# K of the eight own tiles ahead of their V, and the last two FFN column blocks tile by tile with VectorE adds

## What was changed

In the first stage K of all eight own tiles is made in one loop, with a quarter of wv loaded at every second tile and cast by ScalarE at the other; V of the eight tiles follows the loop. The statistics now run one tile ahead of K there. The copies of the first tile's transposes stand ahead of the casts of wk. At the end, the panels n = 30 and 31 leave the loop: the first group's four tiles go through 30, then through 31, and then each tile of the second group goes through 30 and 31, with its own banks. The adds of the residual are all on VectorE, put behind the fold of the next block.

```diff
-        def cast_w(dst, k, t_l):
-            eng = "vector" if k % 2 == 0 else "scalar"
+        def cast_w(dst, k, t_l, eng):
...
         front(0)
-        t_wk = [cast_w(wk_sb, k, l_wk[k]) for k in range(4)]
+        load_x(2)
         turn(0)
-        load_x(2)
-        l_wv = [load_w(wv, k) for k in range(4)]
-        front(1)
-        load_x(3)
+        t_wk = [cast_w(wk_sb, k, l_wk[k], ("vector", "scalar")[k % 2]) for k in range(4)]
         for t in range(8, 12):
             load_cs(t)
-        k_mm(0)
-        turn(1)
-        k_rope(0)
-        front(2)
-        k_mm(1)
-        k_flip(0)
-        turn(2)
-        k_rope(1)
-        k_mm(2)
-        k_flip(1)
-        t_wv = [cast_w(wv_sb, k, l_wv[k]) for k in range(4)]
-        k_rope(2)
-        load_x(4)
-        front(3)
-        turn(3)
-        for t in range(2):
-            v_mm(t)
-            v_ev(t)
-        load_x(5)
+        t_wv = []
+        for t in range(8):
+            front(t + 1)
+            if t in (0, 2, 4, 6):
+                l_wv.append(load_w(wv, t // 2))
+            load_x(t + 3)
+            k_mm(t)
+            turn(t + 1)
+            if t >= 1:
+                k_flip(t - 1)
+            if t % 2 == 1:
+                t_wv.append(cast_w(wv_sb, t // 2, l_wv[t // 2], "scalar"))
+            k_rope(t)
...
-        for t in range(2, NT):
+        front(9)
+        load_x(11)
+        for t in range(8):
+            v_mm(t)
+            v_ev(t)
+            if t == 0:
+                k_flip(7)
+        for t in range(8, NT):
             front(t + 2)
             load_x(t + 4)
-            if t >= 3:
-                turn(t + 1)
-                k_mm(t)
-            if t >= 3:
+            turn(t + 1)
+            k_mm(t)
+            if t >= 9:
                 k_flip(t - 1)
             if 9 <= t < 17:
                 q0_flip(t - 9)
             v_mm(t)
-            if t >= 3:
-                k_rope(t)
-            if t >= 8:
-                load_cs(t + 4)
+            k_rope(t)
+            load_cs(t + 4)
             v_ev(t)
...
-            eng = "vector" if last else "gpsimd"
             for c in range(2):
...
-                p.wait(eng, t_no, t_res)
-                t_o = p.do(eng, lambda e, dc=dc, xc=xc: e.tensor_add(dc, dc, xc), "v" if last else "g")
-                p.wait("sync", t_o)
-                p.dma("sync", out[tt * 128:(tt + 1) * 128, c * 1024:(c + 1) * 1024], dc, "so")
+                rest.append((tt, c, t_no, xr_buf, t_res))
+
+        def add_out(tt, c, t_no, xr_buf, t_res):
+            dc = dacc[:, tt * 2048 + c * 1024:tt * 2048 + (c + 1) * 1024]
+            xc = xr_buf[:, c * 1024:(c + 1) * 1024]
+            p.wait("vector", t_no, t_res)
+            t_o = p.v(lambda e: e.tensor_add(dc, dc, xc))
+            p.wait("sync", t_o)
+            p.dma("sync", out[tt * 128:(tt + 1) * 128, c * 1024:(c + 1) * 1024], dc, "so")
...
-            for db in range(4):
+            for db in range(4 if qt < 3 else 2):
...
+        def block(n, gr, i, bank):
+            tk = None
+            for j in range(16):
+                tk = down(n, gr, i, j, bank)
+            fold(n, gr, i, tk, bank)
+            while rest:
+                add_out(*rest.pop(0))
+
+        for n in (30, 31):
+            for i in range(4):
+                block(n, 0, i, (n % 2, i))
+                if n == 31:
+                    last_ln(i, xr_lo[i], xr_tok[i])
+        for i in range(4):
+            block(30, 1, i, (0, i))
+            block(31, 1, i, (1, i))
+            last_ln(4 + i, stg[i], xr_tok[4 + i])
+        while rest:
+            add_out(*rest.pop(0))
```

More of the change, by code:

```diff
@@ L210, in load_w @@
             return p.dma("sync", wstg[k][:], src[:, k * 2048:(k + 1) * 2048], "sg%d" % k)
-        def cast_w(dst, k, t_l):
-            eng = "vector" if k % 2 == 0 else "scalar"
+        def cast_w(dst, k, t_l, eng):
             p.wait(eng, t_l)
-            if k % 2 == 0:
-                tok = p.v(lambda e: e.tensor_copy(dst[:, k * 2048:(k + 1) * 2048], wstg[k][:]))
+            d = dst[:, k * 2048:(k + 1) * 2048]
+            if eng == "scalar":
+                tok = p.s(lambda e: e.copy(d, wstg[k][:]))
             else:
-                tok = p.s(lambda e: e.copy(dst[:, k * 2048:(k + 1) * 2048], wstg[k][:]))
+                tok = p.do(eng, lambda e: e.tensor_copy(d, wstg[k][:]), "v" if eng == "vector" else "g")
             stg_use[k] = tok
@@ L227, in build_nc @@
         load_x(1)
+        l_wv = []
         bst_free = [None, None]
@@ L933, in up, with down, fold @@
             return tk
-        def down(n, gr, i, j):
+        def down(n, gr, i, j, bank=None):
             db = n % 8 - 4
+            hb, ib = bank or (gr, i)
             p.wait("tensor", t_sign[n, j // 4], t_hid[j, gr])
             if j == 0:
-                p.wait("tensor", acc_free[gr, i])
-            return p.mm(half[gr][:, i * 512:(i + 1) * 512],
+                p.wait("tensor", acc_free[hb, ib])
+            return p.mm(half[hb][:, ib * 512:(ib + 1) * 512],
                         hid[gr][:, j * 512 + i * 128: j * 512 + i * 128 + 128],
                         pan[n % 2][:, j * 512:(j + 1) * 512], j == 0, j == 15, sig=(j == 15))
-        def fold(n, gr, i, t_g):
+        def fold(n, gr, i, t_g, bank=None):
             qt, db = n // 8, n % 8 - 4
@@ L948, in fold @@
             lo = tt * 2048 + db * 512
+            hb, ib = bank or (gr, i)
+            acc = half[hb][:, ib * 512:(ib + 1) * 512]
             p.wait("vector", t_g)
             if qt == 0:
-                t_ = p.v(lambda e: e.tensor_copy(dacc[:, lo:lo + 512], half[gr][:, i * 512:(i + 1) * 512]))
+                t_ = p.v(lambda e: e.tensor_copy(dacc[:, lo:lo + 512], acc))
             else:
@@ L954, in fold @@
                 t_ = p.v(lambda e: e.tensor_add(
-                    dacc[:, lo:lo + 512], half[gr][:, i * 512:(i + 1) * 512], dacc[:, lo:lo + 512]))
+                    dacc[:, lo:lo + 512], acc, dacc[:, lo:lo + 512]))
             t_da[tt, db] = t_
-            acc_free[gr, i] = t_
+            acc_free[hb, ib] = t_
             if qt == 3:
@@ L964, in fold, with last_ln @@
                     bst8[:, tt * 24 + db * 6: tt * 24 + db * 6 + 6], dacc[:, lo:lo + 512]))
-        def last_ln(tt, xr_buf, t_res, last):
+        def last_ln(tt, xr_buf, t_res):
             o = tt * 8
@@ L980, in last_ln @@
             p.wait("scalar", t_nm)
-            eng = "vector" if last else "gpsimd"
             for c in range(2):
                 dc = d[:, c * 1024:(c + 1) * 1024]
-                xc = xr_buf[:, c * 1024:(c + 1) * 1024]
                 t_no = p.s(lambda e, dc=dc: e.activation(dc, dc, AF.Identity, bias=mv8[:, o + 4:o + 5],
                                                          scale=mv8[:, o + 3:o + 4]))
-                p.wait(eng, t_no, t_res)
-                t_o = p.do(eng, lambda e, dc=dc, xc=xc: e.tensor_add(dc, dc, xc), "v" if last else "g")
-                p.wait("sync", t_o)
-                p.dma("sync", out[tt * 128:(tt + 1) * 128, c * 1024:(c + 1) * 1024], dc, "so")
+                rest.append((tt, c, t_no, xr_buf, t_res))
[6 more added lines that the diff above has]
+            p.dma("sync", out[tt * 128:(tt + 1) * 128, c * 1024:(c + 1) * 1024], dc, "so")
         t_hid = {}
+        rest = []
         p.wait("tensor", *t_x2T[0:4])
@@ L1027, in build_nc @@
                 for gr in (1 - U, U):
[L1028 to L1032, removed]
-                        for i in range(4):
[L1034 to L1041, removed]
+                    t_g = [None] * 4
+                    for j in range(16):
+                        for i in range(4):
+                            t_g[i] = tk = down(n, gr, i, j)
+                    for i in range(4):
+                        fold(n, gr, i, t_g[i])
                     if db == 3:
```

## The program it belongs to

```python
# x: (2, 4096, 2048) f32, 32 query heads, 8 KV heads, head size 64, hidden 8192
def attn(x):                       # x is layer-normed
    q, k, v = x @ wq, x @ wk, x @ wv
    q, k = rope(q), rope(k)
    p = softmax(q k^T / 8)         # all 4096 positions
    return (p v) @ wo
def ffn(x):                        # x is layer-normed
    h = relu((x @ sign(up_w).T) * up_scale)
    return (h @ sign(down_w).T) * down_scale * output_scale
x = x + layernorm(attn(layernorm(x)))
x = x + layernorm(ffn(layernorm(x)))
```

## The kernel as it stood

| | |
|---|---|
| time, median of 3 | 2432.42 us (2430.66 to 2563.12) |
| the profiled execution's own time | 2430.39 us |
| its span | 2428.8 us |
| TensorE busy | 2295.6 us, 95% |
| ScalarE busy | 1530.5 us, 63% |
| VectorE busy | 798.1 us, 33% |
| GpSimd busy | 81.3 us, 3% |
| TensorE busy from 50 to 60 us | 0.07 us of 10 |
| TensorE busy from 2390 to 2400 us, and after | 9.79 us of 10, then none |
| GpSimd busy from 2390 to 2420 us | 30 us of 30 |

### Profiler output for the unedited kernel

One profiled execution on the slowest core, in us unless ns is written; L12 is line 12 of the kernel. 1 busy time (PEld: TensorE's weight loads), 2 busy tenths in 40 slices (PEclk: granted clock), 3 DMA queues, 4 the chain that ended last, 5 costly groups with the idle time before them and its releaser, 6 DMA issues.

```text
span 2428.8 us, 29968 instructions; the slowest of 8 cores (2422.3 to 2428.8 us)
## 1 busy us (share of the span) xinstructions
PE 2295.6 (95%) x11136; PEld 882.5 (36%) x11136; DVE 798.1 (33%) x1165; ACT 1530.5 (63%) x1477; POOL 81.3 (3%) x89
## 2 busy tenths in 40 slices
PE   2999999999999999999999998899999999999995
PEld 1544542222222222222222233344444444444442
DVE  4556633233332233223422444212121122112256
ACT  4635669999999999999999964322223222232224
POOL 0000000000000000000000000000000000000006
PEclk9999999999999999999999999999999999999997
DMA  8422422200000020423325644644334443344553
GB/s 248 145 91 92 146 59 47 35 1 1 1 1 1 4 32 1 74 40 62 78 48 92 119 132 146 217 171 159 139 139 156 171 159 139 139 154 169 175 196 139
DMA packets 45532, 249.98 MB, mean 103 GB/s; under 512 B 9424, under 2 KB 9424, under 8 KB 21200
## 3 DMA queue, kind: packets, MB, share of 16 engines
q1 hardware_dynamic: 34272, 211.96, 24.8%
q0 software_dynamic: 9936, 35.69, 9.2%
q10 hardware_dynamic: 1184, 0.43, 0.1%
HBM read 266.96 MB, written 16.78 MB: 117 GB/s over the span
## 4 chain that ended last, share of the span: by engine, by line
PE 82%; ACT 7%; issue 4%; DVE 4%; DMA 2%; POOL 1%; POOLq 0%; DVEq 0%; SPq 0%; ACTq 0%
PE woP L62 35%; PE pv L62 20%; PE sc L62 12%; PE fP L62 5%; ACT ex L500 4%; PE vP L62 4%; PE kP L62 3%; PE qP L62 1%; DMA wstg<-wk 1%; PE tpP L66 1%; DVE bst L257 1%; POOL dacc L988 1%; DVE nsA L524 0%; DMA sf_sb<-dns 0%; ACT dacc L985 0%
## 5 line engine op out<-in xcount | busy, mean ns | idle before, releaser
L500 ACT ACTIVATE ex<-sc,ebias 128x1024 bf16<-128x1024 f32 x1024 | 1065.9, 1128 | 9.5 <-PE sc L62 4.7
L62 PE MATMUL pv<-ex,VT 128*128 128x512 bf16 x2048 | 626.1, 385 | 6.0 <-DVE nsA L524 4.5
L784 ACT ACTIVATE pan<-stg 128x2048 bf16<-128x2048 f32 x128 | 234.3, 1897 | 614.4 <-PE woP L62 602.1
L62 PE MATMUL woP<-xn2Tb,pan 128*128 128x512 bf16 x1024 | 233.1, 381 | 7.9 <-DVE hidb L929 6.5
L62 PE MATMUL woP<-xn2Ta,pan 128*128 128x512 bf16 x1024 | 234.1, 382 | 6.6 <-DVE hida L929 5.5
L62 PE MATMUL woP<-pan,hidb 128*128 128x512 bf16 x1024 | 223.6, 379 | 0.0
L62 PE MATMUL woP<-pan,hida 128*128 128x512 bf16 x1024 | 223.6, 379 | 0.0
L62 PE MATMUL sc<-QTb,KT 64*128 64x512 bf16 x1024 | 200.1, 385 | 16.7 <-ACT ex L500 8.3
L62 PEld LDWEIGHTS pv<-ex,VT 128*128 128x128 bf16 x2048 | 119.1, 97 | 246.9 <-issue 246.9
L62 PE MATMUL sc<-QTa,KT 64*128 64x512 bf16 x1024 | 200.3, 386 | 8.8 <-ACT ex L500 1.1
L62 PEld LDWEIGHTS woP<-xn2Ta,pan 128*128 128x128 bf16 x1024 | 100.8, 99 | 129.7 <-issue 11.0
(11 more groups left out here) (103 smaller groups left out, 1729.1 us busy)
## 6 DMA issues: line engine op xcount, KB each, us to landing
stg<-upw SPq DMA_DIRECT2D x64, 1024.0 KB, 8.5
stg<-dnw SPq DMA_DIRECT2D x64, 1024.0 KB, 8.4
xb<-x SPq DMA_DIRECT2D x32, 1024.0 KB, 5.6
wo<-wo POOLq DMA_DIRECT2D x48, 512.0 KB, 6.4
out<-dacc SPq DMA_DIRECT2D x16, 512.0 KB, 2.7
wqA<-wq POOLq DMA_DIRECT2D x12, 512.0 KB, 11.8
wstg<-wk SPq DMA_DIRECT2D x4, 1024.0 KB, 19.7
wstg<-wv SPq DMA_DIRECT2D x4, 1024.0 KB, 17.0
```

Of the source, the lines that this page charges most:

```text
L62: return self.do("tensor", lambda e: e.matmul(out, lhsT, rhs, start=start, stop=stop), "t" if sig else None)
L500: t_e[s] = p.s(lambda e: e.activation(ex[s % NE][:], sc[s % 2][:], AF.Exp, bias=ebias[:], scale=0.125))
L784: t_sign[n, k] = p.s(lambda e: e.activation(pan[n % 2][:, k * 2048:(k + 1) * 2048], stg[sl][:], AF.Sign))
```

## A guess before measuring

The prediction took the start to be bound by a round through VectorE, ScalarE and TensorE, no single engine, and the end by VectorE. Its sum was 2431 + 20 - 6 = 2445 us, range 2433 to 2454.

## On the chip

The kernel needs nearly the same time, 0.47% more.

The changed kernel takes 2445.08 us (median of 20), beside 2435.03 us for the kernel before; the ratio is 1.0047, 95% interval 1.0032 to 1.0062. In some executions of either kernel the cores of one die are slowed at a lower clock; without these the medians are 2444.9 and 2432.4 us, and the ratios given here are taken from the others alone. The profiled execution's span is 2443.4 us, 14.6 us longer than the one before (2428.8 us). Predicted were 2445 us, with a range of 2433 to 2454.

The account below looks back on a forecast made before the run.

Parts of the forecast that it names:

- The round of 10.2 to 11 us a tile, and its cause: Loop over K: each tile pays the whole trip through VectorE, ScalarE and TensorE, flip behind transposes, estimated 10.2 to 11 us.
- V in 28 us, tile 9 turned near 136 us: After the loop over K: V of eight tiles follows densely, 8 x 3.45 = 28 us; tile 9 turned near 136 us.
- V had filled the gaps: First stage of the kernel before: V's work filled gaps in K's work; tile 9 was turned at 114.6 us.
- the old order had normalized one tile further ahead: First stage of the kernel before: normalization ran one tile further ahead than in the new order; no separate size given.
- Copies ahead of casts give back 1 us: Start of the kernel: copying the first tile's transposes before casting wk was to return about 1 us.
- The sum: Whole kernel: base 2431 us, plus 20 lost at the start, minus 6 gained at the end, makes 2445 us.
- The start as a whole: First stage, K then V up to the turn of tile 9: predicted to lose about 20 us.
- VectorE holds the end, which gains 6 us: End of the kernel: VectorE becomes the limit after TensorE stops near 2400 us; ending at 2422 to 2423 gains about 6 us.
- the 14 adds: End of the kernel: residual adds on VectorE, put at 1.3 us each.
- normalization, adds and store after the last scalars: End of the kernel: normalization, two adds and the last store, some 10 us after the last scalars finish near 2412 us.
- The adds' 2.5 us beside GpSimd's go away: End of the kernel: the 2.5 us each that VectorE's operations take beside GpSimd's adds was to vanish.
- its base of 2431 us: Whole kernel: the starting time to which the predicted loss and gain were applied, 2431 us.

## Review

### Why the prediction was right

The main cause of the slower time is the order inside the loop over K of the eight own tiles. There the flip (the transposition of the rotated K) of tile t-1 stands behind the transposes of tile t+1 on TensorE. These wait for statistics that VectorE takes only after the rotation of tile t-1, and VectorE can begin the rotation of tile t only behind the copy of that flip. Each tile then pays a whole round through VectorE, ScalarE and TensorE, 11.1 us, where K and V together had taken 8.0 us a tile. With the flip put ahead of the transposes, and nothing else, the kernel took 2428.9 us instead of 2445.1. With the statistics also taken one tile earlier it took 2424.0 us; the old start with the new end took 2422.3, so the order of this loop accounts for about 21 of the 22.8 us that the new start costs.

- *The round of 10.2 to 11 us a tile, and its cause.* Right in the cause, and just above the estimate in size: 11.1 us on average, as the rotation of tile 0 begins at 32.2 us and that of tile 7 at 110.2 us. The flip moved ahead made it 8.7 us; the statistics two tiles ahead, with the flip left, made it 8.6 us and 2434.0 us; both together 7.5 us and 2424.0 us.
- *V in 28 us, tile 9 turned near 136 us.* Mis-sized: V took 30.4 us (109.5 to 139.9 us). TensorE had waited for normalization in each round, its granted clock was 0.50 from 107 to 110 us and 0.77 from 110 to 116 us (1.00 would be 2.4 GHz), and V's first tile took 5.23 us instead of 3.45.
- *V had filled the gaps.* This was part of the reason given, but V by itself has no great price. With flip and statistics both moved, V still followed all of K, and the kernel took 2424.0 us, beside 2422.3 us for the old start with the same end. That the old order had normalized one tile further ahead was the part that counts: doing so again, alone, brought 2434.0 us.
- *Copies ahead of casts give back 1 us.* They gave 3.0 us: the first rotation begins at 32.18 us instead of 35.16, because K's matmuls start as each quarter of wk is cast (read from the trace; no run moved the copies alone). The sum took this 1 us off twice: its rounds are counted from 34 us, not 35.16, and 136 - 114.6 is 21.4. The start as a whole cost 25.2 us, where about 20 were predicted: V began 1.5 us later than the sum had it and took 2.4 us longer.
- *VectorE holds the end, which gains 6 us.* Right that VectorE becomes the limit, but the gain was put too small: TensorE's last matmul is 19.0 us ahead of the end instead of 29.0. In the sum two terms were too high: the 14 adds took 1.18 us each and not 1.3, and normalization, adds and store after the last scalars took 7.8 us and not 10.
- *The adds' 2.5 us beside GpSimd's go away.* They do, but the prediction did not see that leaving the adds on GpSimd would be better. With the start as before and the new order of blocks the kernel took 2417.8 us with the adds on GpSimd and 2422.3 with them on VectorE: GpSimd's adds slowed VectorE by 9.7 us, its own 14 adds cost it 16.5.

So the sum, 20 lost and 6 gained, had the right mechanism in both terms; the measured 25 and 10 differ from it by 5 and 4 us, and these nearly cancel. That the predicted time fits to a fraction of a microsecond is partly this cancelling, and its base of 2431 us lies 1.4 us below the 2432.4 measured for the kernel before. What keeps the last 2 us of the start, with both moves made, stays open: the trace shows a wait of 4.96 us for the load of x and one of 2.06 us for the last cast of wv, which no run took away.

### What to carry to other kernels

When a loop is reordered so that one engine has more room, follow one tile round all engines in program order, and ask on each engine what stands ahead of the instruction that the next engine waits for: a round of short instructions on three engines can cost more than the busiest one. A small consumer of the last tile (here a flip of 0.4 us) belongs ahead of a producer for the next that may have to wait. And before work is moved off an otherwise idle engine because it slows a busy one, weigh what the busy engine then has to do itself: here 16.5 us of adds to be rid of 9.7 us.

### What the runs showed of the hardware

Beside GpSimd's adds, VectorE's scaling with both inputs in SBUF took up to 2.91 us instead of 0.69 (not each time: with the new order of blocks and the adds on GpSimd, nine ran beside them, of which two stayed at 0.69 and seven took 1.27 to 2.91), while the add that reads one input from PSUM stayed at 0.67 to 0.69 us and the statistics at 0.69 us. The Trainium skill, "SBUF — State Buffer", section "Who interferes with whom", says that a VectorE instruction with two SBUF inputs contends with a GpSimd instruction that reads SBUF, and one with at most one SBUF input outside the 2-port modes does not; the traces here agree. The Trainium skill, "Perfetto Trace Analysis", section "Optimizing Scalar/DVE Operations", says that moving work between the two might not help because of the shared port; here leaving the adds on GpSimd did help: 12.8 us from the last matmul to the end, 19.2 us with them on VectorE.

TensorE's granted clock fell within the loop over K (1.00 is 2.4 GHz, 0.50 is 1.2 GHz). With the flip moved, a wait of 3.58 us is followed by 16 transposes in 1.87 us and a tile's K in 5.55 us at a granted clock of 0.57, and the next tile, without such a wait, has 1.06 and 3.61 us at 1.00.
